# Second attention run batch by batch, with 128-column value products, and NF4 levels moved to the end of each group of the first attention

## The diff under test

In the second attention the batch becomes the outer loop and the key/value head the inner one. High and low parts of keys and queries are stacked on 96 partitions, so a unit's scores are two products of 256 columns in place of two of 512. To be laid out so, the queries are stored to DRAM and loaded again. In the value products the transposed probabilities are the stationary operand and 128 columns of a tile of values and ones the moving one; of the 128 result columns 17 stay, and the 17th is the row sum, so the division comes after the product, on 16 heads at a time. Copies of transposed probabilities alternate between ScalarE and VectorE. The output projection and residual of a batch are put into the loop, and the layer norm is taken over half of the batches at a time, the first half in the loop. Scores rotate through three banks, the fourth serves the output. In the first attention VectorE's levels and ScalarE's signs of the NF4 work are counted out differently over a group, with more of them behind the last additions.

```diff
@@ first attention, ScalarE (loop over heads) @@
                     attn_high(h - 1)
-                    nf4_signs(4)
+                    nf4_signs(2)
@@ first attention, VectorE @@
                 for h in (1, 2, 3):
                     if h > 1:
                         bias_and_max(h - 1)
+                        nf4_levels(1)
                         normalize(h - 1)
-                    nf4_levels(6 if h == 2 else 5)
+                    nf4_levels(5 if h == 1 else 4)
                     attn_low(h - 1)
-                    nf4_levels(2)
                 bias_and_max(3)
...
                 for t in range(NB):
                     add_out(1, t)
-                    nf4_levels(2 if t < 2 else 1 if t < NB - 1 else N_NF - level[0])
+                    nf4_levels(3 if t == 0 else 2 if t < 6 else 1 if t < NB - 1 else N_NF - level[0])
@@ second attention @@
-    UNITS = 2 * NB
+    UNITS = NB * KV1
+    ROWS = 2 * 3 * DH1
+    VW = DH1 + 1
+    LAG_T, LAG_V = 3, 4
...
+        extra = M.pj[3]
+        at_step = lambda c: NB * c + 13
+        out_steps = lambda c: (NB * c + 16, NB * c + 17)
+        acc_step = lambda c: NB * c + 18
+        ln_step = lambda t: NB * (t + 4) + 19
+        LN_EARLY = 3
+        STEPS = NB * (NB - 1) + 19
+        wo_steps = [2 + k for k in range(KT)]
@@ loads @@
+            for b in range(2):
+                sp.wait_ge(s_zero, b + 1)
+                load_keys(b)
+            store_queries(0)
+            sp.wait_ge(s_qout[0], 16 * 2 * KT)
+            load_queries(0)
+            load_queries(1)
             for k in range(KT):
                 sp.wait_ge(s_w_lo, k + 1)
+                sp.wait_ge(s_proj, 2 * KT)
                 sp.dma_start(M.w_raw[:, k, :], wo1[:, k, :]).then_inc(M.s_wraw[k], 16)
+            store_queries(1)
@@ GpSimd: the scaling of probabilities leaves @@
-                    pool.tensor_tensor(p, p, rsum[:, m % 4, :].unsqueeze(2).broadcast_to([P, REP1, S]),
-                                       ALU.mult).then_inc(s_prob, 1)
@@ VectorE: row sums leave, half of the copies and the division come @@
-                    dve.tensor_reduce(sums, prob[:, m % 4, :].rearrange("p (a k) -> p a k", a=REP1), AX.X,
-                                      ALU.add).then_inc(s_rsum, 1)
...
+                if 0 <= m < UNITS and m % 2 == 1:
...
+                    dve.tensor_copy(probT[:, 1, :], M.tp[1][:, :]).then_inc(s_pTc[1], 1)
...
+                dve.reciprocal(sums, heads[:, :, DH1]).then_inc(s_rec, 1)
+                dve.wait_ge(s_rec, q + 1)
+                dve.tensor_tensor(attn[:, c % 2, i * 256:(i + 1) * 256].rearrange("p (h d) -> p h d", d=DH1),
+                                  heads[:, :, 0:DH1], sums.unsqueeze(2).broadcast_to([P, QUAD * REP1, DH1]),
+                                  ALU.mult).then_inc(s_norm, 1)
@@ TensorE @@
-                    pe.matmul(M.pj[n % 4][:, :], qr[:, par, tile(b)], k_hi[:, par, b, :, :], start=True, stop=False)
-                    pe.matmul(M.pj[n % 4][:, :], qr[:, par, tile(b)], k_lo[:, par, b, :, :], start=False,
-                              stop=True).then_inc(s_score, 1)
+                    for i in range(2):
+                        mm = pe.matmul(M.pj[n % 3][:, 256 * i:256 * (i + 1)], qs[0:ROWS, b % 2, 2 * j + i, :],
+                                       kd[0:ROWS, b % 2, j, :, :].rearrange("p a k -> p (a k)"), start=True, stop=True)
+                    mm.then_inc(s_score, 1)
...
-                        mm = pe.matmul(M.sc[(m // QUAD) % 2][0:rows, tile(m % QUAD)], vwin[:, par, b, window],
-                                       probT[:, m % 2, tile(a)], start=(a == 0), stop=(a == REP1 - 1))
+                        col = ((m % QUAD) * REP1 + a) * VW
+                        mm = pe.matmul(M.sc[q % 2][:, col:col + P], probT[:, m % 2, tile(a)], vones[:, m * VW:m * VW + P],
+                                       start=True, stop=True)
...
+                for c in range(NB):
+                    if n == at_step(c):
+                        pe.wait_ge(s_norm, 2 * c + 2)
...
+                        for k in range(KT):
+                            mm = pe.transpose(extra[:, tile(k)], attn[:, c % 2, tile(k)], M.ident[:, :])
+                        mm.then_inc(s_at, 1)
+                    for i, step in enumerate(out_steps(c)):
+                        if n == step:
+                            output(c, (2 * i, 2 * i + 1))
+                for t in range(LN_EARLY):
+                    if n == ln_step(t):
+                        pe.wait_ge(s_acc, t + 5)
+                        ln.transpose(pe, t, ln_bank(t))
+            for t in range(LN_EARLY, NB):
...
+                ln.transpose(pe, t, ln_bank(t))
```

More of the change, by code:

```diff
@@ L512, in attention0_phase @@
     s_ndq = sem("s_ndq")
-    s_ktwice = sem("s_ktwice")
-    M.first = FirstNorm(M, sem)
+    M.first = HalfNorm(M, sem, "f0_ln")
     s_tin, s_tchain, s_tsign, s_tlev = (sem(f"s_tail_{n}") for n in ("in", "chain", "sign", "level"))
@@ L1080, in attention1_phase @@
     s_qlo = sem("s_a1_qlo")
+    s_qout = [sem(f"s_a1_qout{j}") for j in range(2)]
     s_zero = sem("s_a1_zero")
+    s_ones = sem("s_a1_ones")
+    s_vin = sem("s_a1_vin")
     s_in = [sem(f"s_a1_in{i}") for i in range(2)]
@@ L1085, in attention1_phase @@
     s_exp = sem("s_a1_exp")
-    s_vzero = sem("s_a1_vzero")
-    s_vin = sem("s_a1_vin")
-    s_turn = sem("s_a1_turn")
     s_pT = sem("s_a1_pT")
-    s_pTc = sem("s_a1_pTc")
+    s_pTc = [sem(f"s_a1_pTc{i}") for i in range(2)]
     s_pv = sem("s_a1_pv")
-    s_rsum = sem("s_a1_rsum")
     s_rec = sem("s_a1_rec")
-    s_prob = sem("s_a1_prob")
+    s_norm = sem("s_a1_norm")
+    s_at = sem("s_a1_attn_transposed")
     s_ahi = sem("s_a1_ahi")
@@ L1116, in attention1_phase @@
-        ln = TailNorm(M, sem, "f1_ln", prob[:, 0:2, :])
+        rec = sb("rec1", [P, 2, QUAD * REP1], F32, local)
+        ln = HalfNorm(M, sem, "f1_ln", xn)
         block = local.enter_context(nc.Block())
-        wo_steps = [2 * (k + 3) for k in range(KT)]
-        DMAS = 4 * REP1
+        by_k = lambda bank: bank[:, :].rearrange("p (k s) -> p k s", k=KT)
+        by_head = lambda bank: bank[:, 0:QUAD * REP1 * VW].rearrange("p (h e) -> p h e", e=VW)
+        extra = M.pj[3]
+        at_step = lambda c: NB * c + 13
@@ L1121, in _, with load_keys, load_queries, store_queries @@
+        out_steps = lambda c: (NB * c + 16, NB * c + 17)
[3 more added lines that the diff above has]
+        STEPS = NB * (NB - 1) + 19
+        ln_bank = lambda t: extra if t < LN_EARLY else M.pj[t % 3]
+        wo_steps = [2 + k for k in range(KT)]
         @block.sync
         def _(sp):
+            def load_keys(b):
+                for a in range(2):
+                    for part, src in enumerate((0, 1, 0)):
+                        sp.dma_start(kd[rows16(a, part), b % 2, :, a, :].bitcast(F32),
+                                     M.k1_rows[src].rearrange("j d t -> d j t")[:, :, tile(b)]).then_inc(s_in[b % 2], 16)
+            def load_queries(b):
+                for a in range(2):
+                    for part, src in enumerate((0, 0, 1)):
+                        sp.dma_start(qs[rows16(a, part), b % 2, :, :].bitcast(F32),
+                                     M.q_rows[src].rearrange("(u a d) t -> a d u t", a=2, d=DH1)[a][:, :, tile(b)]).then_inc(s_in[b % 2], 16)
+            def store_queries(j):
+                for t in range(KT):
+                    n = KT * j + t
+                    sp.wait_ge(s_qhi, n + 1)
+                    sp.dma_start(M.q_rows[0][t * P:(t + 1) * P, half(j)], q_hi[:, t, half(j)].bitcast(F32)).then_inc(s_qout[j], 16)
+                    sp.wait_ge(s_qlo, n + 1)
+                    sp.dma_start(M.q_rows[1][t * P:(t + 1) * P, half(j)], q_lo[:, t, half(j)].bitcast(F32)).then_inc(s_qout[j], 16)
+            for b in range(2):
[5 more added lines that the diff above has]
+            load_queries(1)
@@ L1140, in _ @@
-            sp.dma_start(M.shift[:, :], nibble_shift).then_inc(M.s_shift, 16)
-            for u in range(3):
-                load_gptq(sp, (M.raw_first, M.scale_first, M.zeros_first), M.s_first_in[u], gq, gs, M.zp, 0, u)
+            store_queries(1)
+            sp.dma_start(M.shift[:, :], nibble_shift).then_inc(M.s_shift, 16)
+            for b in range(2, NB):
+                if b == 4:
+                    sp.wait_ge(s_qout[1], 16 * 2 * KT)
+                    for u in range(3):
+                        load_gptq(sp, (M.raw_first, M.scale_first, M.zeros_first), M.s_first_in[u], gq, gs, M.zp, 0, u)
+                sp.wait_ge(s_score, NB * (b - 1))
+                load_keys(b)
+                load_queries(b)
@@ L1177, in _ @@
             for n in range(2 * KT):
+                j, t = divmod(n, KT)
                 act.wait_ge(s_proj, n + 1)
-                act.activation(q_hi[:, n // 2, half(n % 2)], M.pj[n % 4][:, :], ACT.Copy, scale=DH1 ** -0.5).then_inc(s_qhi, 1)
-            def step(g, n, first=False):
-                if first and n in wo_steps:
```

(208 more changed lines are left out.)

137 lines of the change are left out of this document (38 added, 99 removed).

## The computation

```python
x = x + jnp.tanh(g_xattn[0]) * _L0_xattn_ref(_layernorm(x), ctx_4096, mask, ...)   # first attention
x = x + jnp.tanh(g_ffn[0])   * _L0_ffn_ref(_layernorm(x), ...)                     # NF4 weights
x = x + jnp.tanh(g_xattn[1]) * _L1_xattn_ref(_layernorm(x), ctx_4096, ctx_4096, ...)  # second attention
x = x + jnp.tanh(g_ffn[1])   * _L1_ffn_ref(_layernorm(x), ...)
# _L1_xattn_ref, 32 query heads, 8 key/value heads, head width 16
scores = jnp.einsum('bhqd,bhkd->bhqk', q, k) * scale
probs = jax.nn.softmax(scores, axis=-1)
out = jnp.einsum('bhqk,bhkd->bhqd', probs, v).transpose(0, 2, 1, 3).reshape(b, sq, DIM) @ Wo
```

## Where the time went without the edit

| what | us |
|---|---|
| time, median of 3 (1555.91 to 1559.38) | 1557.62 |
| the profiled execution's own time | 1559.65 |
| its span in the profile | 1557.7 |
| TensorE busy in the span | 1454.6 (93%) |
| VectorE busy | 1135.4 (73%) |
| ScalarE busy | 858.2 (55%) |
| GpSimd busy | 429.2 (28%) |
| one NF4 level on VectorE, mean (128x512, 462 of them) | 0.793 |
| VectorE idle before its 112 additions of the first attention's output, all released by TensorE | 18.6 |

### Its profile

How to read it: one execution, slowest core, us unless ns; L and a number is a source line. 1 busy time by engine, 2 the same in 40 slices (tenths; PEclk the granted TensorE clock), 3 DMA queues, 4 the chain that set the end, 5 groups by cost and what they waited for, 6 DMA issues and landing times. The chain is left out here.

```text
span 1557.7 us, 24646 instructions
## 1 busy us (share of the span) xinstructions
PE 1454.6 (93%) x7373; PEld 1212.8 (78%) x7374; DVE 1135.4 (73%) x1835; ACT 858.2 (55%) x2000; POOL 429.2 (28%) x408
## 2 busy tenths in 40 slices
PE   4779999999999999999999998999978999789998
PEld 3657887887888888888878887888766788578877
DVE  7587898889788887888987146685554888777733
ACT  5277477476676666674764342564324888233221
POOL 4323332333343143143333110000005555043300
PEclk8999999999999999999999999999999999989999
DMA  5411210310302212112112003110004442054201
GB/s 172 162 52 48 89 50 31 103 45 20 114 34 66 68 54 69 52 47 88 44 37 74 1 28 127 55 41 1 1 1 108 100 104 76 1 166 124 65 14 41
DMA packets 66138, 100.17 MB, mean 64 GB/s; under 512 B 8679, under 2 KB 33928, under 8 KB 65928
## 3 DMA queue, kind: packets, MB, share of 16 engines
q1 hardware_dynamic: 58300, 84.26, 17.3%
q0 software_dynamic: 2240, 7.34, 1.8%
q10 hardware_dynamic: 5548, 7.94, 1.4%
HBM read 84.62 MB, written 12.80 MB: 63 GB/s over the span
## 5 line engine op out<-in xcount | busy, mean ns | idle before, releaser
L199 DVE SCALAR_TENSOR_TENSOR ncode<-nsign,ncode 128x512 f32<-128x512 bf16 (+1 forms) x462 | 366.1, 793 | 61.2 <-ACT nsign L736 28.2
L736 ACT ACTIVATE nsign<-nnorm 128x512 bf16<-128x512 f32 x420 | 247.5, 626 | 51.6 <-DVE ncode L199 46.5
L668 POOL CAST qk_hi<-raw_qk 128x512 fp32r<-128x512 f32 x62 | 44.9, 724 | 369.3 <-PE pj L941 355.5
L744 ACT ACTIVATE prob<-prob,nmax 128x128 f32<-128x128 f32 x256 | 99.2, 389 | 50.2 <-DVE nmax L856 50.2
L939 PE MATMUL pj<-v_hi,cT_hi 128*128 128x512 f32 x264 | 104.3, 395 | 7.0 <-ACT V L701 7.0
L939 PE MATMUL pj<-cT_hi,qk_hi 128*128 128x512 f32 x256 | 105.9, 414 | 0.3 <-ACT V L701 0.2
L940 PE MATMUL pj<-v_lo,cT_hi 128*128 128x512 f32 x264 | 103.4, 392 | 0.0
L939 PE MATMUL pj<-xT_hi,qk_hi 128*128 128x512 f32 x256 | 101.3, 396 | 0.5 <-ACT V L701 0.5
L941 PE MATMUL pj<-cT_hi,qk_lo 128*128 128x512 f32 x256 | 101.8, 398 | 0.0
L940 PE MATMUL pj<-cT_lo,qk_hi 128*128 128x512 f32 x256 | 101.8, 397 | 0.0
L941 PE MATMUL pj<-v_hi,cT_lo 128*128 128x512 f32 x256 | 100.1, 391 | 0.0
(11 more groups left out here) (250 smaller groups left out, 3778.9 us busy)
## 6 DMA issues: line engine op xcount, KB each, us to landing
raw_qk<-in_wqk SPq DMA_DIRECT2D x31, 512.0 KB, 4.4
raw_o<-in_wo SPq DMA_DIRECT2D x32, 256.0 KB, 2.7
nraw<-in_nf_src POOLq DMA_DIRECT2D x28, 256.0 KB, 4.1
raw_v<-in_wv SPq DMA_DIRECT2D x28, 256.0 KB, 4.5
nf_dq<-nraw ACTq DMA_DIRECT2D x28, 256.0 KB, 2.8
raw<-nf_dq SPq DMA_DIRECT2D x22, 256.0 KB, 2.9
raw_first<-in_gq SPq DMA_DIRECT2D x18, 256.0 KB, 2.8
k1d_hi<-k_dram SPq DMA_DIRECT2D x32, 128.0 KB, 2.6
```

Source lines behind the costliest of these rows:

```text
L199: return dve.scalar_tensor_tensor(code, sign, float(NF4_CODE[k + 1]), code, op0=ALU.min, op1=ALU.max)
L668: pool.tensor_copy(dst, src).then_inc(s_whi, 1)
L736: act.activation(nsign[:, k % 4, :], nnorm[:, c % 2, :], ACT.Sign, bias=-nf4_threshold(lev)).then_inc(s_nsign, 1)
L744: e = act.activation(prob[:, h % 2, tile(b)], prob[:, h % 2, tile(b)], ACT.Exp, bias=nmax[:, h % 2, b:b + 1], accum_out=rsum[:, h % 2, b:b ...
```

## A guess before measuring

TensorE was taken to bound the kernel where the change acts. About 17 us less net from the second attention and 3 us less from the first gave 1537 us, range 1523 to 1550.

## Measured

The edit cost 0.8% of the run time.

The changed kernel takes 1570.03 us (median of 4 runs, 1567.42 to 1574.02) against 1558.05 us (1555.91 to 1559.38) for the kernel before on the same chip: a ratio of 1.008, 95% interval 1.0056 to 1.0105, so it is 0.8% slower. The profiled execution took 1567.42 us with a span of 1565.6 us.

A forecast was written before the change was run, and what follows sets the result against it.

The forecast's parts named there:

- Second attention, 17 us less: Second attention: loop stays near 123 us, tail falls from about 45 to 25, about 3 us added at the start.
- a unit of 1.53 us: Second attention's loop on TensorE: halving streamed score columns saves about 0.28 us of a late unit's 1.80.
- A loop that stays near 123 us: Second attention: 64 units take 98 us on TensorE, and the output projection moved in adds 25 us.
- The 3 us put down for the way of the queries through DRAM: Second attention's start: queries through DRAM and a later load of output weights cost perhaps 3 us.
- The tail: After the second attention's last unit: about 45 us of work falls to 25, only last batch and half the normalization.
- First attention, 3 us less: First attention: seven levels a group leave the loop over heads; shorter probability wait outweighs longer V-copy wait, 3 us less.
- a shorter wait for the normalized probabilities: First attention: TensorE's 17.8 us wait for VectorE shortens as seven levels a group leave the loop over heads.
- later copies of V: First attention: VectorE enters the next group later, lengthening TensorE's 7.0 us wait for ScalarE's copies of V.
- The way to the slower side, 20 us and 1561 us: First attention: seven levels, 5.5 us, less 2.7 absorbed; 2.9 us over seven groups make 20 us; slower given 0.08.
- its idle time before the additions: First attention, end of a group: VectorE's idle time absorbs only 2.7 us of the moved levels' 5.5.

## Afterwards

### Why the prediction was wrong

The main cause: the seven NF4 levels per group that were moved behind the last additions make VectorE come late to the next group of heads, 9.23 us after its scores instead of 3.79; from then on ScalarE's signs wait for VectorE's levels, its copies of V and of the transposed probabilities stand behind the signs, and TensorE waits for the copies. In six groups, the second to the seventh, the second head's scores start 5.35 us later than before, 32 us in all. The moved levels alone, without the rest of the change, took the kernel from 1557.1 to 1588.0 us; with the second attention's part alone it took 1536.9 us; the changed kernel with only these seven levels of VectorE cut to 16 of 512 columns took 1542.7 us, and with only ScalarE's seven signs cut so 1568.2 us, close to the 1570.0 of the whole change. In the stretch of these six groups the second attention's part alone took 655.1 us, the changed kernel 686.1, and the one with the cut levels 658.1: the cut gives back 28 of 31 us. In its whole time that kernel stays 5.8 us above the second attention's part alone; 3.0 us of this lie in these groups, and the rest is within the spread of the runs (1533.2 to 1542.1 us and 1539.4 to 1547.2 us).

The eighth group, which has no NF4 work of its own, agrees with this: in the changed kernel VectorE enters it 10.1 us after its scores, later than any of the six, but the second head follows after 37.14 us, as before. ScalarE has no signs there and idles 2.12 us ahead of each of the last two copies of V, waiting for TensorE. No run took the signs and levels out of another group to show it alone.

**Second attention, 17 us less: right.** From its projections to the end the trace has 372.5 us against 389.6, 17.1 us less. The terms: a unit of 1.53 us was forecast and is 1.58. A loop that stays near 123 us was forecast and is 126.8 against 123.5; it waits for the reloaded queries, 2.4 us, and for a copy of transposed probabilities by ScalarE, 3.5 us, and from 1221.7 to 1232.8 us, behind the first of these waits, the granted clock is 0.50, the lower level of 1.2 GHz (0.95 in the mean over the loop). The 3 us put down for the way of the queries through DRAM are in this difference; no run shows them alone. The tail was to fall from about 45 to 25 us and fell from 49.6 to 31.2; the last block took 1.8 us less, which was not forecast. So the sizes of loop and tail were each a few us too low, and their difference held. That it came out at 17.1 is partly luck: in the six kernels with the new second attention this whole stretch took 371.5 to 376.5 us, in the two with the old one 388.2 and 389.6, so the gain is 12 to 18 us.

**First attention, 3 us less: this step failed.** The prediction weighed a shorter wait for the normalized probabilities against later copies of V and took the first to be the larger. The first is small: the wait was 17.8 us before and 14.7 in the changed kernel, and with the last seven signs and levels of a group cut to 16 columns and the loop over heads thinned as in the change it was 19.2 us, against 18.6 us with the old counts of signs and levels. The second is the term that was mis-sized: the moved levels cost 31 to 33 us (1588.0 less 1557.1, and 1570.0 less 1536.9), through the copies of V and, which the prediction did not name here, the copies of the transposed probabilities.

**The way to the slower side, 20 us and 1561 us: the mechanism was named, its size was not.** It said that VectorE would come to the next group 5.5 us later, less 2.7 us which its idle time before the additions would absorb, and that the rest, 2.9 us in each of seven groups, would reach TensorE through the maxima and V copies. VectorE did come 5.4 us later, and nothing was absorbed at that place: the idle time lies before the first addition (2.65 us at one group's end before, 2.78 after), the moved levels lie behind it. What reached TensorE was 5.35 us in each of six groups. The forecast gave a slower kernel a chance of 0.08.

**A term that was missing: the left-out stores of the doubled keys.** The first group of heads is 5.7 us shorter in the changed kernel. The kernel before stores the keys of the second attention twice over to DRAM, and the load of the first NF4 weights that VectorE takes stands behind these four stores; the change leaves them out. In the two kernels with these stores VectorE's first work on the NF4 weights began at 70.1 and 71.2 us, in the six without at 57.7 to 59.2 us; no run took the stores away alone, so this cause is argued and not shown. This hid part of the loss: 31 to 33 us lost, 6 us won, 25 us later at the second attention.

**What absorbs, and how much.** Moving three levels in place of seven cost nothing: 1537.2 us against 1536.9. VectorE then came 5.78 us after the scores and the last copy of V was 2.0 us later than before, but the second head's scores started at 37.16 us, as before. In the kernel before TensorE is busy without a gap in these 37.14 us, and the copies are ready ahead of it; that lead takes up three levels, and about 2 us of lateness. Seven overran it. The size of the loss beyond it, 5.35 us per group where VectorE came 3.45 us later than with three levels, is not wholly accounted for: the seventh copy of V comes 4.1 us later than with three levels, and the eighth 5.3, 1.2 more, where VectorE's levels run beside GpSimd's splits.

### What to carry to other kernels

Work that is moved off a waiting engine's path lands on another: look at which engine enters the next stage last, and by how much its followers in that stage can be late, before filling the end of a loop body. Idle time helps only if it lies behind the place where the work is put; and slack can be further down, in the lead of the copies over the engine that bounds. How much it takes up is found by trying: here three levels cost nothing and seven cost 31 us. When two changes come together, split the span at the same events in both traces first: here a gain of 17 us and a loss of 25 us stood on either side of one line.

### What the runs showed of the hardware that was not expected

The old value products with 64 columns of weights took longer than those with 128. An early unit of the kernel before (timeline of TensorE), heads in the lower half:

```profile
1204.28 0.50 PE L1291 MATMUL pj<-k1d_hi,qr 128*128 128x512 f32 x1
...
1205.38 1.09 PE L1314 MATMUL sc<-probT,vwin 128*64 128x128 f32 x8
1206.40 0.50 PE L1291 MATMUL pj<-k1d_hi,qr 128*128 128x512 f32 x1
```

The products take 1.02 us and the unit 2.12; with 128 columns, as in the late unit shown before the change, they take 0.82 us and the unit 1.80. The streamed columns and the clock, 1.00, are the same. It is not a matter of early and late: the loop takes eight units with 64 columns and eight with 128 in turn, four times over, and all but the few units with a wait take 2.1 and 1.8 us in step with the columns. The four transposes beside the products differ too, 0.53 against 0.43 us. No run changed the columns alone, and why fewer of them take longer stays open.

A VectorE level is slower where GpSimd splits weights. In the changed kernel (timelines of VectorE and of GpSimd) six levels at 435 us take 0.78 us each, with GpSimd idle; the level at 448.86 takes 1.64 us:

```profile
435.47 4.67 DVE L199 SCALAR_TENSOR_TENSOR ncode<-nsign,ncode 128x512 f32<-128x512 bf16 x6
...
448.86 1.64 DVE L199 SCALAR_TENSOR_TENSOR ncode<-nsign,ncode 128x512 f32<-128x512 bf16 x1
```

```profile
448.66 1.29 POOL L666 TENSOR_TENSOR qk_lo<-raw_qk,qk_hi 128x512 fp32r<-128x512 f32 x1 [0.18 <-POOL qk_hi L663]
449.89 1.07 POOL L663 CAST v_hi<-raw_v 128x512 fp32r<-128x512 f32 x1
```

The Trainium skill, SBUF — State Buffer, section "Who interferes with whom", states that an instruction of VectorE with two inputs in SBUF contends with one of GpSimd that reads SBUF. The rows agree with it, a level reads signs and codes there; no run here took GpSimd's work away to show it alone.
